# Interaction products from three real products instead of four

### What does this kernel compute?

```python
attn_r = out_r @ Wo_r.T + bo_r
attn_i = out_i @ Wo_i.T + bo_i
R = jnp.einsum('bnd,ned->bne', attn_r, int_Wr) - jnp.einsum('bnd,ned->bne', attn_i, int_Wi)
I = jnp.einsum('bnd,ned->bne', attn_r, int_Wi) + jnp.einsum('bnd,ned->bne', attn_i, int_Wr)
```

### Which lines change?

R and I are made from three real products: P3 = (attn_r + attn_i) Wr, P2 = attn_i (Wi + Wr) and P1 = attn_r (Wi - Wr), with R = P3 - P2 and I = P3 + P1. VectorE makes the weight difference and the weight sum in place (`mix_weights`) and the operand sum (`both_sum`); a third operand and a third weight are split into high and low parts. The attention products alternate real and imaginary tiles. The interaction products come in the order P1, P2, P3. I moves from a copy on ScalarE to an addition on VectorE. The `o` tile holds one half, split in two transfers for real and imaginary of each part, and is loaded when the attention products before have ended.

```diff
-        o = [[sb(f"oT_{half}{part}", [P, HALF // BLK, 2, DT, BLK], F32R) for part in ("hi", "lo")] for half in range(2)]
-        attn = [sb(f"attn_{part}", [P, 2, DT, HALF], F32R) for part in ("hi", "lo")]
-        w_raw = sb("wi_raw", [P, 2, DT, 512])
-        w = [sb(f"wi_{part}", [P, 2, DT, 512], F32R) for part in ("hi", "lo")]
+        o = [sb(f"oT_{part}", [P, 2, HALF // BLK, DT, BLK], F32R) for part in ("hi", "lo")]
+        attn = [sb(f"attn_{part}", [P, 3, DT, HALF], F32R) for part in ("hi", "lo")]
+        w_raw = sb("wi_raw", [P, 3, DT, 512])
+        w = [sb(f"wi_{part}", [P, 3, DT, 512], F32R) for part in ("hi", "lo")]
...
             def load_o(n, half, is_first):
+                u = 2 * n + half
                 if not is_first:
-                    sp.wait_ge(attn_done, 8 * (2 * n + half - 1))
-                for part in range(2):
-                    sp.dma_start(o[half][part][:, :, :, :, :].rearrange("p b e d q -> p b (e d q)").bitcast(F32),
-                                 t["oT"][part, half * 8:half * 8 + 8, :, n].rearrange("b p e d q -> p b (e d q)"))\
-                        .then_inc(o_loaded[half], 16)
+                    sp.wait_ge(attn_done, 8 * u)
+                for e in range(2):
+                    for part in range(2):
+                        sp.dma_start(o[part][:, e, :, :, :].rearrange("p b d q -> p b (d q)").bitcast(F32),
+                                     t["oT"][part, half * 8:half * 8 + 8, :, n, e].rearrange("b p d q -> p b (d q)"))\
+                            .then_inc(o_loaded[e], 16)
...
             with sp.Fori(1, N) as n:
+                load_w(n)
                 load_o(n, 0, False)
-                load_w(n)
                 load_o(n, 1, False)
...
             def ri_products(n, half):
                 u = 2 * n + half
-                pe.wait_ge(attn_lo, 8 * (u + 1))
-                pe.wait_ge(w_lo, 8 * (n + 1))
                 for r in range(4):
                     if r >= 2:
                         pe.wait_ge(r_done, 4 * u + r - 2 + 5)
-                        pe.wait_ge(i_done, 4 * u + r - 2 + 5)
                     rows = slice(r * P, (r + 1) * P)
                     first = 4 * (r % 2)
 
-                    for j, terms in enumerate((((0, 0),), ((1, 1),), ((0, 1), (1, 0)))):
-                        for a, (e, m) in enumerate(terms):
-                            for kt in range(DT):
-                                mm = mm3(pe, bank[:, first + j, :], attn[0][:, e, kt, rows], attn[1][:, e, kt, rows],
-                                         w[0][:, m, kt, :], w[1][:, m, kt, :],
-                                         (a, kt) == (0, 0), (a, kt) == (len(terms) - 1, DT - 1))
+                    for m in (DIFF, SUM, REAL):
+                        if r == 0:
+                            pe.wait_ge(w_lo, 12 * n + 4 * (m + 1))
+                            if m == DIFF:
+                                pe.wait_ge(attn_lo, 8 * u + 7)
+                            elif m == SUM:
+                                pe.wait_ge(attn_lo, 8 * (u + 1))
+                                pe.wait_ge(both_raw, 4 * u + 1)
+                            else:
+                                pe.wait_ge(both_lo, 4 * (u + 1))
+                        for kt in range(DT):
+                            mm = mm3(pe, bank[:, first + m, :], attn[0][:, m, kt, rows], attn[1][:, m, kt, rows],
+                                     w[0][:, m, kt, :], w[1][:, m, kt, :], kt == 0, kt == DT - 1)
                         mm.then_inc(ri_done, 1)
...
+            def mix_weights(n):
+                dve.wait_ge(w_loaded, 32 * (n + 1))
+                dve.tensor_tensor(w_raw[:, DIFF, :, :], w_raw[:, SUM, :, :], w_raw[:, REAL, :, :],
+                                  ALU.subtract).then_inc(w_mixed, 1)
+                dve.wait_ge(w_mixed, 2 * n + 1)
+                dve.tensor_tensor(w_raw[:, SUM, :, :], w_raw[:, SUM, :, :], w_raw[:, REAL, :, :],
+                                  ALU.add).then_inc(w_mixed, 1)
...
+            def both_sum(u, dt):
+
+                dve.scalar_tensor_tensor(out=rr[:, dt % 2, :], in0=bank[:, 2 * dt + 1, :], scalar=bo[:, 1, dt:dt + 1],
+                                         in1=rr[:, dt % 2, :], op0=ALU.add, op1=ALU.add).then_inc(both_raw, 1)
...
+                for dt in range(DT):
                     if half == 0:
-                        dve.wait_ge(w_hi, 8 * n + j + 1)
-                        dve.tensor_tensor(w[1][:, e, dt, :], w_raw[:, e, dt, :], w[0][:, e, dt, :].bitcast(F32),
-                                          ALU.subtract).then_inc(w_lo, 1)
-                    dve.wait_ge(attn_hi, 8 * u + j + 1)
-                    dve.scalar_tensor_tensor(out=attn[1][:, e, dt, :], in0=bank[:, j, :],
-                                             scalar=bo[:, e, dt:dt + 1], in1=attn[0][:, e, dt, :].bitcast(F32),
+                        for x in range(3 * dt, 3 * dt + 3):
+                            weights_lo(n, x)
+                    dve.wait_ge(real_raw, 4 * u + dt + 1)
+                    dve.tensor_tensor(attn[1][:, 0, dt, :], rr[:, dt % 2, :], attn[0][:, 0, dt, :].bitcast(F32),
+                                      ALU.subtract).then_inc(attn_lo, 1)
+                    if dt:
+                        both_to_lo(u, dt - 1)
+                    dve.wait_ge(attn_hi, 8 * u + 2 * dt + 2)
+                    dve.scalar_tensor_tensor(out=attn[1][:, 1, dt, :], in0=bank[:, 2 * dt + 1, :],
+                                             scalar=bo[:, 1, dt:dt + 1], in1=attn[0][:, 1, dt, :].bitcast(F32),
                                              op0=ALU.add, op1=ALU.subtract).then_inc(attn_lo, 1)
+                    both_sum(u, dt)
+                both_to_lo(u, DT - 1)
                 for r in range(4):
                     first = 4 * (r % 2)
                     dve.wait_ge(rr_copied, 4 * u + r + 1)
                     if not (isinstance(u, int) and u == 0):
                         dve.wait_ge(ri_stored[r], 16 * u)
-                    dve.wait_ge(ri_done, 12 * u + 3 * r + 2)
-                    dve.tensor_tensor(ri[:, r, 0, :], rr[:, r % 2, :], bank[:, first + 1, :],
-                                      ALU.subtract).then_inc(r_done, 1)
+                    dve.tensor_tensor(ri[:, r, 0, :], rr[:, r % 2, :], bank[:, first + SUM, :], ALU.subtract)
+                    dve.tensor_tensor(ri[:, r, 1, :], rr[:, r % 2, :], bank[:, first + DIFF, :],
+                                      ALU.add).then_inc(r_done, 1)
+                    if half == 1 and r == 1 and has_next:
+                        mix_weights(n + 1)
 
             for j in range(5):
                 split.lo(dve, j)
             dve.sem_inc(r_done, 4)
             dve.wait_ge(consts_loaded, 16)
+            mix_weights(0)
             dve.wait_ge(bias_done, 1)
```

More of the change, by code:

```diff
@@ L1028, in interaction_products @@
     HALF = B // 2
+    DIFF, SUM, REAL = range(3)
     with ExitStack() as mem:
@@ L1050, in interaction_products @@
         bias_ready = chip.sem("d_bias_ready")
-        o_loaded = [chip.sem(f"d_o_loaded{half}") for half in range(2)]
+        o_loaded = [chip.sem(f"d_o_loaded{e}") for e in range(2)]
         w_loaded = chip.sem("d_w_loaded")
+        w_mixed = chip.sem("d_w_mixed")
         w_hi = chip.sem("d_w_hi")
@@ L1057, in interaction_products @@
         attn_lo = chip.sem("d_attn_lo")
+        real_raw = chip.sem("d_real_raw")
+        both_raw = chip.sem("d_both_raw")
+        both_hi = chip.sem("d_both_hi")
+        both_lo = chip.sem("d_both_lo")
         ri_done = chip.sem("d_ri_done")
@@ L1060, in interaction_products @@
         r_done = chip.sem("d_r_done")
-        i_done = chip.sem("d_i_done")
         ri_stored = t["ri_stored"]
@@ L1070, in load_w @@
             def load_w(n):
[L1071 to L1074, removed]
+                for m, slot in ((0, REAL), (1, SUM)):
+                    if not (isinstance(n, int) and n == 0):
+                        sp.wait_ge(w_lo, 12 * n)
+                    sp.dma_start(w_raw[:, slot, :, :].rearrange("p k f -> p (k f)"),
+                                 t["wint"][n][:, m].rearrange("p k f -> p (k f)")).then_inc(w_loaded, 16)
             def load_o(n, half, is_first):
+                u = 2 * n + half
                 if not is_first:
-                    sp.wait_ge(attn_done, 8 * (2 * n + half - 1))
-                for part in range(2):
-                    sp.dma_start(o[half][part][:, :, :, :, :].rearrange("p b e d q -> p b (e d q)").bitcast(F32),
-                                 t["oT"][part, half * 8:half * 8 + 8, :, n].rearrange("b p e d q -> p b (e d q)"))\
-                        .then_inc(o_loaded[half], 16)
+                    sp.wait_ge(attn_done, 8 * u)
[4 more added lines that the diff above has]
+                            .then_inc(o_loaded[e], 16)
             split.load(sp, 4)
@@ L1088, in _ @@
             sp.wait_ge(t["o_stored"], 32 * (NBLK + 1))
-            load_o(0, 1, True)
```

(91 more changed lines are left out.)

### What does the profiler show before the change?

One profiled execution on the slowest core, in us unless ns is written; L12 is line 12 of the kernel. 1 busy time (PEld: TensorE's weight loads), 2 busy tenths in 40 slices (PEclk: granted clock), 3 DMA queues, 4 the chain that ended last, 5 costly groups with the idle time before them and its releaser, 6 DMA issues. The chain is left out here.

```text
span 3415.9 us, 42998 instructions
## 1 busy us (share of the span) xinstructions
PE 3223.0 (94%) x16784; PEld 2703.7 (79%) x16784; DVE 1389.0 (41%) x2270; ACT 970.6 (28%) x1558; POOL 208.1 (6%) x275
## 2 busy tenths in 40 slices
PE   9999999998999999997999999997999999668986
PEld 7888888887888888887999999997778887445565
DVE  3222222224411251135566656665121111498882
ACT  3111111114411351133333333332221121345432
POOL 4000000000111110120000000000000000000000
PEclk9999999999999999998999999998999999899998
DMA  5222222224633352354212221224323220211000
GB/s 167 75 77 77 76 75 77 77 92 134 175 96 98 107 174 75 98 154 148 98 72 75 98 98 57 91 98 147 149 103 125 111 80 25 111 70 56 31 31 7
DMA packets 121753, 323.11 MB, mean 95 GB/s; under 512 B 22464, under 2 KB 22480, under 8 KB 116048
## 3 DMA queue, kind: packets, MB, share of 16 engines
q1 hardware_dynamic: 96816, 240.23, 20.4%
q0 software_dynamic: 24864, 81.89, 8.1%
HBM read 219.31 MB, written 102.76 MB: 94 GB/s over the span
## 5 line engine op out<-in xcount | busy, mean ns | idle before, releaser
L41 PE MATMUL psum<-w_hi,x_hi 128*128 128x512 f32 x1152 | 449.2, 390 | 7.7 <-DVE w_lo L205 7.7
L42 PE MATMUL psum<-w_lo,x_hi 128*128 128x512 f32 x1152 | 449.1, 390 | 0.0
L43 PE MATMUL psum<-w_hi,x_lo 128*128 128x512 f32 x1152 | 448.9, 390 | 0.0
L41 PE MATMUL psum<-h_hi,w_hi 128*128 128x512 f32 x1024 | 400.7, 391 | 3.2 <-DVE s_lo L502 3.2
L42 PE MATMUL psum<-h_lo,w_hi 128*128 128x512 f32 x1024 | 399.3, 390 | 0.0
L43 PE MATMUL psum<-h_hi,w_lo 128*128 128x512 f32 x1024 | 399.3, 390 | 0.0
L205 DVE TENSOR_TENSOR w_lo<-w_raw,w_hi 128x512 fp32r<-128x512 f32 x144 | 99.0, 693 | 559.5 <-ACT w_hi L171 559.3
L475 DVE TENSOR_TENSOR w_lo<-w_raw,w_hi 128x512 fp32r<-128x512 f32 x176 | 121.6, 692 | 441.6 <-ACT w_hi L417 440.9
L171 ACT ACTIVATE w_hi<-w_raw 128x512 fp32r<-128x512 f32 x144 | 90.8, 631 | 602.9 <-PE psum L43 602.9
L41 PEld LDWEIGHTS psum<-w_hi,x_hi 128*128 128x128 f32 x1152 | 216.9, 188 | 52.8 <-DVE x_lo L220 7.7
L42 PEld LDWEIGHTS psum<-w_lo,x_hi 128*128 128x128 f32 x1152 | 216.9, 188 | 45.0
(11 more groups left out here) (238 smaller groups left out, 6112.5 us busy)
## 6 DMA issues: line engine op xcount, KB each, us to landing
w_raw<-in_w SPq DMA_DIRECT2D x320, 256.0 KB, 2.7
y_scratch<-y_rows POOLq DMA_DIRECT2D x64, 256.0 KB, 2.3
z<-y_scratch POOLq DMA_DIRECT2D x16, 1024.0 KB, 6.1
oT_scratch<-o_hi SPq DMA_DIRECT2D x16, 1024.0 KB, 4.0
oT_scratch<-o_lo SPq DMA_DIRECT2D x16, 1024.0 KB, 5.9
ri_in<-RI_scratch SPq DMA_DIRECT2D x8, 2048.0 KB, 7.9
sT_scratch<-s_hi POOLq DMA_DIRECT2D x60, 256.0 KB, 6.9
sT_scratch<-s_lo POOLq DMA_DIRECT2D x60, 256.0 KB, 8.2
```

The lines of the kernel that those rows point to most:

```text
L41: pe.matmul(out, a_hi, b_hi, start=start, stop=False)
L42: pe.matmul(out, a_hi, b_lo, start=False, stop=False)
L43: return pe.matmul(out, a_lo, b_hi, start=False, stop=stop)
```

### How long did it take before?

| | us |
|---|---|
| time before, median of 3 runs | 3420.15 (3417.87 to 3421.19) |
| span of the profiled execution | 3415.9 |
| busy TensorE, matmuls | 3223.0 (94%) |
| busy VectorE | 1389.0 (41%) |
| busy ScalarE | 970.6 (28%) |
| busy TensorE in 2420 to 2940 us | 506.49 of 520 |
| busy VectorE in 2420 to 2940 us | 78.87 of 520 |
| busy ScalarE in 2420 to 2940 us | 90.03 of 520 |
| DMA traffic in 2420 to 2940 us | 92 GB/s |

### What was expected?

The prediction took TensorE to be the bound from about 2398 to 2940 us. Its terms summed as 3420 - 87 - 11 + 3 + 3 + 1 = 3329 us, with a range of 3318 to 3344 us.

### What happened to the run time?

Faster: a run takes 2.7% less time than it did.

The kernel after takes 3325.91 us (median of 4 runs, 3320.91 to 3328.32) against 3420.03 us (3417.87 to 3421.19) for the kernel before: the ratio is 0.9725, with a 95% interval from 0.9712 to 0.9737. That is 94.1 us less. The profiled execution has a span of 3324.0 us against 3415.9 us.

What follows compares the result with a forecast made beforehand.

Steps and rivals of the forecast that it cites:

- Fewer matmuls: Interaction phase on TensorE: 384 matmuls go, issued 0.227 us apart, all on the path; 87 us less.
- The new order: Boundary from attention to interaction: most of TensorE's 12.8 us wait for VectorE's last low parts goes; 11 us less.
- New waits in the first halves: First halves: VectorE's added work, about 4.9 us against 5.5 us of TensorE per tile pair, is tight; 3 us more.
- The start: Stage start: first weight mix stands ahead of the bias sum and ends late, as weights land late; 3 us more.
- The end: Stage end: R and I both follow the last product on VectorE; 1 us more.
- The mix itself: First weight mix on VectorE at the stage's start: estimated at two times 2.7 us, from four 512-wide splits.
- The rival that was named: Loads of o: land 46 us after issue, TensorE waits 13 us eight times, about 3430 us; chance of slower 0.02.

### Why the prediction came close, with terms that missed

The change made the kernel 94.1 us faster, to 3325.91 us. The main cause is the 384 interaction matmuls that are no longer made, eight units of 48: when a kernel with all else of the change made one of its three products twice, so that the number was the old one, it took 3412.64 us, 86.7 us more, and the stage took 87.0 us more. TensorE was the engine that set the end of this stage before and still is; the profile after has it busy for 420.00 of 420 us in the stretch behind the start.

The forecast was 3329 us, from five terms. The total came within 3.1 us in part by luck: the gain of the order was 5.5 us larger and 3 us of waits did not come, while the start cost about 4 us more than was allowed for it.

- **Fewer matmuls, forecast 87 us: measured 86.7 us.** The step from one matmul's start to the next, 0.227 us, was the right price. The printed mean of 390 ns would have given 150 us; these matmuls overlap.
- **The new order, forecast 11 us: under-sized.** The order alone, put on the kernel before with its four products kept, took 3402.38 us against 3418.89 us, 16.5 us less. The reason given was right: the first product needs only the real half, whose last low part VectorE ended at 2425.28 us in the kernel after, ahead of the first interaction product at 2425.87 us, and the eight gaps are gone. But the forecast took the idle time that the row prints, 12.8 us, and deducted from it. In the kernel before, the boundary, read from start to start, cost 1.96 us and then a slow 0.34 us step, where both are 0.23 us now: 1.84 us each, 14.7 us for eight. Of the remaining 1.8 us, 1.1 us is TensorE's clock at the start of the stage, which rose earlier in that execution (its first 14 attention steps took 4.71 us against 5.82 us); the other 0.7 us is inside what such runs scatter by.
- **New waits in the first halves, forecast 3 us: none.** The profile after shows TensorE without an idle stretch there; VectorE waited for ScalarE, not the other way. In the second pair of attention tiles of the first unit VectorE was still idle for 1.1 of 5.6 us.
- **The start, forecast 3 us: mis-sized, it cost about 7 us.** The forecast saw that the mix of the weights stood ahead of the bias sum and that the weights come late. It set this against 13.4 us in which VectorE idled ahead of the bias sum. That idle time hid nothing, because the weights came when it was over: at 2393.90 us in the kernel before, 1.4 us behind the bias sum, and at 2396.68 us in the kernel after. TensorE's 8.0 us are 2.9 us until the weights came, 4.65 us for the two mixes, and 0.5 us for the bias sum and its hand-over; the bias sum needed neither weights nor mix. The four o transfers that now stand ahead of the weights are the smaller part: the weights were issued 10.3 us later, but came only 2.8 us later, 1.4 us of which the stages ahead had taken. The forecast's 17.3 us from issue to landing was the median of the three later loads; the first load of the kernel before took 21.3 us from its issue to its first use. With the bias sum moved ahead of the mix TensorE waited 0.62 us there instead of 8.02, the kernel took 3318.82 us, 7.1 us less, and the stage itself kept its 441.4 us.
- **The end, forecast 1 us: about right.** From TensorE's last matmul of the stage to the first work of ScalarE on the next stage's data it is 11.6 us after and 10.8 us before.

The mix itself was estimated at two times 2.7 us from four 512-wide splits; the trace has 2.29 us each, 0.44 us less than four such splits at 0.683 us. From these two widths one column costs 1.04 ns and an instruction about 0.15 us besides, an estimate, and a wide instruction pays the second part once. The Trainium skill, in "VectorE: DVE Perf Modes", section "The TRN2 errata — SBUF-src ops pay a fixed extra latency per instruction", gives (N + 151) / 0.96 ns for an fp32 tensor_tensor addition; by that 2048 elements take 2291 ns and 512 take 691 ns. The trace agrees within 2%, with 2285 and 2292 ns for the two mixes and 680 to 692 ns for the groups of 512-wide additions and subtractions.

The rival that was named, a single o tile whose smaller pieces land too late, did not come about; the 46 us to landing that it assumed stood on no row. The kernel before with that tile alone took 3419.91 us, a ratio of 0.9999 (0.999 to 1.0009), and no wait of TensorE for it appears in its trace. A part of 1 MB landed 7.9 to 9.9 us after its issue (medians of 14), against a phase of 33 us in the kernel after, which shows no such wait either. The Trainium skill, in "DMA: Bandwidth & Descriptors", section "Specifications", puts the smallest transfer for line rate at 512 bytes; pieces of 1 KB are above that, and the run agrees in that they cost no time.

### What carries over to other kernels?

Where TensorE has no gaps, price a removed matmul by the distance between starts, not by its printed length, and check that the added work on the other engines fits under what is left. Price a gap from start to start too, with the slow step behind it. When an engine's in-order program gets new work at a stage's start, look at what that work waits for: idle time of the engine is no room for it if its operands come only when that time ends. Everything behind it inherits the wait, and an independent short operation that another engine needs belongs ahead of it.

### What did the runs show of the hardware?

The 8.0 us wait at the start did not cost clock on top. TensorE's bias products, two columns wide, already ran at a granted clock of 0.52, and after the wait it was 0.66 from 2402 to 2407 us and 1.00 from 2420 us on. 0.50 is the 1.2 GHz level, 1.00 the 2.4 GHz level. The attention matmuls at the start are 0.43 us apart at the lower level and 0.23 us at the higher. The kernel before, which waited only 0.7 us there, began at the same low level and made 12 steps at it; the kernel after made 8, and the kernel with the bias sum first, which waited 0.6 us, made 8 as well. The kernel before with nothing but the new order also waited 0.7 us and made 6, with the same first 12 matmuls. So the number differs between runs that have no such wait, and with it about 1 us of the time.

A weight load that SyncE issued 10.3 us later was usable only 2.8 us later, so here the time of issue did not tell when the data came. Why the two differ no run isolates.
